# Row maxima of the first attention issued as pairs on the two row halves

### What is the reference?

```python
q = q * cos + _rotate_half(q) * sin
k = k * cos + _rotate_half(k) * sin
scale = hd ** (-0.5)
attn = jnp.einsum('abhqd,abhkd->abhqk', q, k) * scale
attn = jax.nn.softmax(attn, axis=-1)
out = jnp.einsum('abhqk,bhkd->abhqd', attn, v)
```

### What was edited?

From unit 16 on (the second group) the units are ordered so that two successive ones are the same query tile on the two row halves. Both are issued at an even step, behind one wait; odd steps issue none. The reduction uses the same order. The gap fillers write the bank of the unit that is next by the new order, and the fillers beside units end one step earlier.

```diff
+        SINGLE = 16
-        FILL_UNTIL = -3
+        FILL_UNTIL = -4
...
+        def max_of(n):
+
+            g, m = divmod(n, GP * TT)
+            if n < SINGLE:
+                return g, m // TT // 2, m % TT, m // TT % 2
+            return g, m // (2 * TT), m // 2 % TT, m % 2
...
-            def max_unit(n):
-                g, j, qt = n // (GP * TT), n // TT % GP, n % TT
-                a, h = divmod(j, 2)
-                wait(pe, max_reduced, n - 2)
+            def max_pair(n):
+
+                for unit in (n, n + 1):
+                    max_unit(unit, n + 1)
+
+            def max_unit(n, last=None):
+                g, a, qt, h = max_of(n)
+                wait(pe, max_reduced, (last or n) - 2)
...
-                unit = k + AHEAD + 1
+                unit = k + AHEAD + (1 if k % 2 else 2)
                 wait(pe, max_reduced, unit - 2)
                 keep_busy(n, pM[unit % 3])
...
-                if k + AHEAD < UNITS:
+                if k + AHEAD < SINGLE:
                     max_unit(k + AHEAD)
+                elif k + AHEAD < UNITS and k % 2 == 0:
+                    max_pair(k + AHEAD)
...
             def reduce_unit(n):
-                g, j, qt = n // (GP * TT), n // TT % GP, n % TT
-                p = j // 2 + j % 2 * HALF
+                g, a, qt, h = max_of(n)
+                p = a + h * HALF
                 dve.wait_ge(max_filled, n + 1)
-                if j == 0 and qt == 0:
+                if n % (GP * TT) == 0:
```

### Where does the old version spend its time?

One profiled execution on the slowest core, in us unless ns is written; L12 is line 12 of the kernel. 1 busy time (PEld: TensorE's weight loads), 2 busy tenths in 40 slices (PEclk: granted clock), 3 DMA queues, 4 the chain that ended last, 5 costly groups with the idle time before them and its releaser, 6 DMA issues.

```text
span 211.3 us, 4691 instructions; the slowest of 8 cores (210.2 to 211.3 us)
## 1 busy us (share of the span) xinstructions
PE 196.5 (93%) x1755; PEld 126.1 (60%) x1755; DVE 137.0 (65%) x298; ACT 127.8 (61%) x223; POOL 112.4 (53%) x156
## 2 busy tenths in 40 slices
PE   6999989999989899988989989999999999999993
PEld 6854544433443454447956747666766767657893
DVE  2989999868978664406539555565575676456651
ACT  2249959786875659690765746366747466481080
POOL 6363763997970005902520591839576686870370
PEclk9999999999999999999999999999999999999999
DMA  6999600000001000000000000335161615240001
GB/s 143 273 250 288 235 12 0 5 0 0 3 10 28 3 3 0 0 5 5 0 0 0 3 0 0 24 29 37 17 46 11 43 14 40 23 32 5 0 0 53
DMA packets 9095, 8.65 MB, mean 41 GB/s; under 512 B 1136, under 2 KB 7408, under 8 KB 8944
## 3 DMA queue, kind: packets, MB, share of 16 engines
q1 hardware_dynamic: 9072, 8.35, 22.0%
HBM read 6.31 MB, written 0.26 MB: 31 GB/s over the span
## 4 chain that ended last, share of the span: by engine, by line
PE 63%; DVE 15%; ACT 9%; issue 5%; POOL 4%; DMA 2%; ACTq 0%; DVEq 0%; POOLq 0%
PE bank L1039 8%; PE bank L844 6%; PE bank L1051 5%; PE bank L782 5%; PE bank L834 4%; PE bank L993 4%; DVE a_neg_max L1542 4%; PE bank L923 3%; PE bank L730 2%; PE bank L721 2%; ACT a_probs L1305 2%; PE bank L1015 2%; PE bank L1063 2%; POOL a_probs L636 2%; PE bank L967 2%
## 5 line engine op out<-in xcount | busy, mean ns | idle before, releaser
L1542 DVE TENSOR_REDUCE a_neg_max<-bank 128x1 f32<-128x512 f32 x64 | 40.8, 684 | 7.6 <-PE bank L782 7.4
L1305 ACT ACTIVATE a_probs<-bank 128x1024 f32<-128x1024 f32 x32 | 32.5, 1026 | 12.9 <-PE bank L834 12.6
L1372 ACT ACTIVATE a_probs<-bank 128x1024 f32<-128x1024 f32 (+1 forms) x24 | 22.9, 956 | 13.4 <-PE bank L1039 13.3
L607 POOL TENSOR_TENSOR f_rstd<-f_var,minus_half 128x2 f32<-128x2 f32 x8 | 5.5, 704 | 37.1 <-DVE f_var L1586 37.1
L1660 DVE TENSOR_REDUCE a_neg_max<-bank 128x2 f32<-128x768 f32 (+1 forms) x16 | 17.5, 1092 | 11.1 <-PE bank L1005 11.1
L636 POOL TENSOR_SCALAR_AFFINE_SELECT a_probs<-a_probs 128x256 f32<-128x256 f32 (+1 forms) x24 | 11.9, 514 | 20.5 <-ACT a_probs L1372 20.5
L1051 PE MATMUL bank<-a_probs,x_all 128*64 128x512 f32 (+3 forms) x128 | 19.9, 442 | 0.6 <-POOL a_probs L636 0.6
L844 PE MATMUL bank<-a_probs,a_v_stack 128*32 128x512 f32 x128 | 17.9, 604 | 0.8 <-ACT a_probs L1305 0.8
L652 POOL TENSOR_TENSOR a_probs<-a_probs 128x512 f32<-128x512 f32 (+1 forms) x14 | 15.4, 1099 | 1.6
L1051 PEld LDWEIGHTS bank<-a_probs,x_all 128*64 128x64 f32 x128 | 8.1, 136 | 10.4 <-issue 7.7
L1039 PE MATMUL bank<-b_k,b_k 64*128 64x256 f32 (+2 forms) x88 | 13.9, 319 | 0.0
(11 more groups left out here) (223 smaller groups left out, 510.9 us busy)
## 6 DMA issues: line engine op xcount, KB each, us to landing
a_probs<-b_recip_den SPq DMA_DIRECT2D x48, 32.0 KB, 3.3
x_all<-in_x_all SPq DMA_DIRECT2D x4, 256.0 KB, 4.0
x_all<-in_x_all SPq DMA_DIRECT2D x2, 512.0 KB, 9.9
b_raw<-in_wqk_b SPq DMA_DIRECT2D x1, 1024.0 KB, 13.4
wide_consts<-in_wide SPq DMA_DIRECT2D x1, 704.0 KB, 10.4
fc_q<-in_fc_q SPq DMA_DIRECT2D x2, 256.0 KB, 12.7
b_raw<-in_wv_b SPq DMA_DIRECT2D x1, 512.0 KB, 11.3
b_wo<-in_wo SPq DMA_DIRECT2D x1, 512.0 KB, 11.9
```

The source lines that it names most:

```text
L1305: nc.scalar.activation(PR[kt][:, a:a + HALF + 1:HALF, :], score_slot(n), ACT.Exp, scale=SCALE_A).then_inc(exp_done, 1)
L1372: nc.scalar.activation(to, src, ACT.Exp, scale=SCALE_B).then_inc(b_exp, 1)
L1542: nc.vector.tensor_reduce(NMW[g % 2][:, qt, 32 * p:32 * p + 1], pM[n % 3][:], AX.X, ALU.max, negate=True)\
```

### How fast was the old version?

| what | value |
|---|---|
| median of three runs | 213.41 us |
| the profiled execution's own time | 213.02 us |
| its span on the slowest core | 211.3 us |
| PE busy | 196.5 us (93%) |
| VectorE (DVE) busy | 137.0 us (65%) |
| ScalarE (ACT) busy | 127.8 us (61%) |
| chain that ended last: PE, DVE, ACT | 63%, 15%, 9% |
| granted TensorE clock | 1.0 on the slowest core |

### Faster or slower?

The edit cost 1.1% of the run time.

The changed kernel takes 216.01 us where the kernel before took 213.41: the ratio is 1.0106, with a 95% interval of 1.0085 to 1.0127. It is slower, and outside the predicted range. The ratio is that of four executions; a fifth took 227.1 us with four cores at 0.861 to 0.936 of the clock at once and is not compared. Between the medians the loss is 2.6 us, by the ratio 2.3 us. Busy times hardly moved (PE 196.4 us, VectorE 137.7, ScalarE 128.0); what moved is when the score products come, and on several cores the granted clock of TensorE (PE).

What follows compares the result with a forecast made beforehand. Three loops run close together, with PE issuing in order and on the chain nearly throughout, beside the serial exponential loop and VectorE. The sum was 213.4 - 1.2 - 1.3 + 0.3 = 211.2 us, range 209.6 to 213.2.

Steps and rivals of the forecast that it cites:

- Two products on opposite row halves overlap: Maximum products, 38 to 77 us: two overlap as score products do (0.50 us against 0.49 for one), saving about 2.2 us PE time.
- 1.2 us of that PE time survives, and 1.3 us more comes from VectorE working during the value products: Exponential loop isn't shortened, so perhaps 1.2 of 2.2 us survives; VectorE reducing near 58.5, 62.37, 73.18 us gives 1.3 more.
- The pair's wait for one more reduction costs 0.3 us: Ahead of the scores, about 28 to 37 us, where VectorE is saturated: waiting for one more reduced unit costs 0.3 us.
- The change takes no instruction away except one filler: Whole change: only one filler instruction disappears; the gain was to come from overlapping products and VectorE's reductions.
- Nothing was said of the clock: TensorE's clock: the forecast's sum has no term for it.
- The strongest rival: Scores behind a pair wait one 0.69 us reduction, some four times; freed PE time is lost; about 214.6 us; chance slower 0.13.

### Why was the prediction wrong?

The forecast was 211.2 us, a gain of 2.2; the change cost 2.6 us (216.01 against 213.41).

The main cause is that score products, which feed a serial loop of exponentials, were put behind VectorE's reductions, and that TensorE, idle in that wait, lost half its clock for about 3 us on several cores. The steps of the forecast that failed are that wait, put at 0.3 us, and the clock, put at nothing. With the pairs and the new order kept, but the scores issued ahead of the pair and the gap filler of step 4 in a bank that needs no reduction, the kernel took 213.29 us (213.00 for the kernel before beside it). With only the filler's later wait added to the kernel before, it took 216.92 us (213.07 beside it); TensorE idled 1.29 us at a stretch there, twice as long as for this filler in the changed kernel (0.63), and at least seven of eight cores lost clock in each execution. With that filler left out of the changed kernel, and short products where TensorE waited for VectorE, no core fell under 0.997, and the kernel took 214.12 us, against 214.84 with only the filler's wait gone.

- **Two products on opposite row halves overlap.** Right. A pair takes 0.57 us of PE where one takes 0.50, and sixteen maximum products of one group took 4.2 us instead of 6.1.
- **1.2 us of that PE time survives, and 1.3 us more comes from VectorE working during the value products.** It was right in kind, too large, and outweighed. VectorE's idle time ahead of its reductions fell from 7.4 to 4.8 us, but on a core with full clock the last 24 steps won back only 0.77 us. The exponential loop (scores 0.50 us, exponential 1.02, 1.71 us from start to start) was already nearly what set the pace. The Trainium skill, "TensorEngine Tiling (Array Packing)", section "PSUM Bottleneck", says that tiling speeds up TensorE but not the evacuation of its banks. The trace agrees: the pair takes 0.57 us, its two reductions 1.37.
- **The pair's wait for one more reduction costs 0.3 us.** This step failed. At the first scores it cost 0.59 us alone, since a serial loop keeps a late start; counted from one reduction, the first exponential came after 1.57 instead of 0.98 us. At step 16 the pair waits behind the adding of the maxima, which costs 0.51 us more, and 0.8 us are lost between step 4 and step 22.
- **The change takes no instruction away except one filler.** True, and the one filler fewer costs nothing that shows, as the kernel of 213.29 us lacks it too. But the change also moved the filler of step 4 to the bank of a later unit, and so behind one more reduction and a stacking on VectorE, each 0.68 us long. With the pair's wait, the third exponential came 1.14 us later. With that filler in a free bank and nothing else changed, the kernel took 214.84 instead of 216.01 us.
- **Nothing was said of the clock.** This step failed too. Before the change no core fell under 0.997. After it, four to eight of the eight cores were at 0.983 to 0.992 in each of the executions compared; at 0.50 the value products of one step took 1.93 us instead of 1.06. In these executions the cores that kept their clock had spans of 211.4 to 213.3 us (seven, median 212.0), those that didn't 212.5 to 214.4 us (25, median 213.6); before, all lay at 210.2 to 211.3 us (median 210.8). So I estimate about 1.2 us for the late scores and the rest, 1.1 to 1.4 us, for the clock.
- **The strongest rival, scores waiting for VectorE at about 214.6 us,** named the right mechanism, with too small a chance, and stopped short of the idle PE and its clock.

What stays open: how the 2.6 us (2.3 by the ratio) split exactly between late scores and clock, as late scores bring idle time and idle time a lower clock; and scores ahead of the pair without the filler's new bank wasn't tried. The new order alone is not the cause: with single units, each behind its own wait, it took 213.26 us against 213.07 (ratio 0.9997 to 1.0024).

### What carries over to other kernels?

Where an in-order engine feeds a serial loop, ask of each merged wait what is issued behind it: an instruction that feeds the loop belongs ahead of one that waits for another engine's backlog. A filler is a wait as well as work; when buffers are renumbered, look again at which bank it writes and whose reduction it now needs. Freed time of an engine that isn't the limit turns into idle time, and on TensorE idle time can cost clock, which must stand in the sum.

### What did the runs show of the hardware that was not expected?

With the filler's later wait added to the kernel before, TensorE stalled for 1.29 us, behind a stretch that was otherwise nearly full, and the clock fell to 0.50. On one core it was at 0.56 already in the microsecond in which the stall ended, from 38 to 39 us, and stayed low to past 51 us; on the others it was low for some 3 to 7 us. The slowest core's span went to 217.1 us.

Shorter pieces did it as well, on some cores of an execution and not on others with the same instructions. In the changed kernel, from 37 to 39 us, PE was busy 1.14 us on core 5 and 1.15 us on core 7, and their clock fell right behind; it was busy 1.15 us on core 4 and 1.16 us on core 6, and these kept 1.00.

One such fall, a mean clock of 0.992, goes with a span 1.1 to 1.5 us longer. With pairs from the third group on, 17 cores at 0.992 had a median span of 212.2 us and 63 cores at full clock 210.7 us; with the scores ahead of the pair, ten had 211.6 us and 70 had 210.5 us.

One profile with all clocks at 1.000, as of the changed kernel with its filler in a free bank, doesn't show that a kernel keeps its clock: its four other executions were 1.3 to 1.9 us longer.
